# A three-layer feature-interaction kernel: layer 0's full tiles are made ahead, their low parts by adding DMAs, in place of four steps of the ring

## The chip, the core and the metric

The kernel runs on one core of a Trainium2 chip. The metric is the device time of one launch in microseconds (us). The engines are TensorE (PE in the profile, PEld for its weight loads), VectorE (DVE), ScalarE (ACT), GpSimd (POOL) and SyncE (SP, which here only issues DMAs). Each runs its own list of instructions in order and waits on semaphores for the others.

## The reference

`x` is (512, 39, 16) in float32: batch 512, 39 fields, 16 chunks. For every chunk d independently, three layers:

```python
h = x                                   # (512, 39, 16)
for i, (W, b) in enumerate(zip(Ws, bs)):
    Wr = W.reshape(39, Fk, 128)         # Fk = 39, then 64, 64
    z = jnp.einsum('bfd,bgd->bfgd', x, h)
    cur = relu(jnp.einsum('bfgd,fgl->bld', z, Wr) + b[None, :, None])
    if i != n - 1:
        h, direct = cur[:, :64], cur[:, 64:]
    else:
        direct = cur
    outs.append(direct)
return jnp.concatenate(outs, axis=1).sum(-1)     # (512, 256)
```

## The kernel before

Products lie with 128 (f, g) pairs on the partitions and the batch of 512 in the free dimension; 128 pairs are a **tile**. Layer 0 is folded by symmetry into 7 tiles (the last is a quarter one), layers 1 and 2 have 20 tiles each. Two tiles are a **group**, made by one VectorE multiplication `z = x * h` (`h` lies in PSUM as `x3p`, `h_in1`, `h_in2`).

TensorE takes a tile in one of two ways. A **native** tile is one float32 matmul with `wn`. A **split** tile is three faster float32r products: `wh*zh + wl*zh + wh*zl`. ScalarE rounds the product to `zh` (L468), and the low part `zl = z - zh` comes from GpSimd (L589) or from VectorE (L394). `MIX` says for each group how many tiles are split by VectorE, by GpSimd, or are native: `VV` is (2,0,0), `PP` is (0,2,0), `PN` is (0,1,1). A VV group is multiplied into `zv` in PSUM, ScalarE rounds it, and VectorE subtracts it one step later.

The work of one chunk is skewed over iterations. `STEPS` gives the 24 steps of iteration i in the order that all engines follow: steps 0 to 9 are layer 1 of chunk i, steps 10 to 13 the last four groups of layer 2 of chunk i-1, steps 14 to 17 layer 0 of chunk i+1 (17 is the quarter tile), and steps 18 to 23 the first six groups of layer 2 of chunk i. So step 18 needs `h_in2`, which ScalarE computes (`relu_out(1, ...)`, L478) from layer 1's sum after step 9, and step 0 of the next iteration needs `h_in1` from the sum after step 17 (`relu_out(0, ...)`). `LAG` says how many steps after the layer's last step ScalarE does this in its own list: `LAG[1] = 7` puts it ahead of rounding step 16. After rounding step 17 ScalarE copies the next chunk's `x3` into PSUM (`copy_x3`, L496).

A ring of eight slots (`RING`) holds the groups. VectorE may write a slot, and ScalarE its `zh`, once TensorE has used the group eight before (`group_used`). `xr` holds the rows of x that layer 0 multiplies, loaded in two DMAs for each chunk. Iteration -1 (layer 0 of chunk 0) and layers 1 and 2 of iteration 0 multiply with weights that still lie in the staging buffer, which is the second x buffer `xb[1]`.

Of the kernel before, what the change touches and what calls it, by code (L numbers as in the profile page):

```python
# [37 lines left out]
RING = 8  # L38

LAG = {0: 5, 1: 7, 2: 7}  # L40
# [4 lines left out]
VV, PP, PN, V1 = (2, 0, 0), (0, 2, 0), (0, 1, 1), (1, 0, 0)  # L45
PS = PP
MIX = {0: [VV, PN, PP, V1],
       1: [VV, PN, PP, PN, VV, PN, PP, PN, PN, PS],
# [14 lines left out]
assert len(STEPS) % RING == 0  # L63


def steps_of(i):

    if not isinstance(i, int):
        return list(range(len(STEPS)))
    return [s for s, (_, _, off) in enumerate(STEPS) if 0 <= i + off < D]  # L70
# [17 lines left out]
def tally(counts):  # L88
# [7 lines left out]
    each = sum(counts(*MIX[layer][g]) for layer, g, _ in STEPS)  # L96
# [36 lines left out]
SPLIT_GROUPS = {layer: sum(v + p > 0 for v, p, _ in MIX[layer]) for layer in MIX}  # L133

W2_TAIL_PARTS = TILES[2] // GROUP - TAIL + 1
W_PARTS = {layer: SPLIT_GROUPS[layer] + (layer > 0) for layer in MIX}
# [57 lines left out]
def cin_kernel(nc, x3_rows, xr_rows, x_rows, w0a, w0b, w1, w1n, w2, w2n, b, ident_dram, out):  # L194
    with ExitStack() as ctx:
# [16 lines left out]
        zh = sb("zh", [P, RING // 2 * 3, B], F32R)  # L212
# [18 lines left out]
        xr_in = [sem(f"xr_in{g}") for g in range(2)]  # L231
        xr_first = sem("xr_first")
# [4 lines left out]
        w0_folded, w0_native = sem("w0_folded"), sem("w0_native")  # L237
# [20 lines left out]
        def _(sp):  # L258
# [13 lines left out]
            def iteration(i, par):  # L272

                first, last = (i == 0, i == D - 2) if isinstance(i, int) else (False, False)
                if not (first or last):
                    sp.wait_ge(x3_ready, i + 2)
                    load_x3(i + 2)
                for q in range(x_loads):
                    g = max(XLOAD * q, XLOAD * q + 1, key=ORDER.index)
# [15 lines left out]
                if not last:  # L295
                    for q in range(2):
                        sp.wait_ge(z_made, groups_over(i, STEP[0, XLOAD * q + 1]))
                        load_shifted(i + 2, q)
# [52 lines left out]
        def _(dve):  # L351
            def make(i, s, par):
# [5 lines left out]
                if layer == 0 and isinstance(i, int) and i < 0 and g == 0:  # L358
                    dve.wait_ge(xr_first, 16)
                    dve.wait_ge(x3_ready, 1)  # L360
                elif layer == 0:
                    dve.wait_ge(xr_in[g // XLOAD], 16 * (i + 2))
                    if g == 0:
                        dve.wait_ge(x3_ready, i + 2)
                else:
# [3 lines left out]
                    if g == 0:  # L369
                        dve.wait_ge(h_ready[layer], 2 * (i + 1))  # L370
# [405 lines left out]
```

## Time and profile before

| | us |
|---|---|
| median of 3 runs | 567.96 (567.93 to 568.71) |
| the profiled execution, its own time | 569.13 |
| its span, first to last instruction | 567.3 |
| period of one iteration in the steady loop | 33.80 |

| engine | busy, share of the span |
|---|---|
| PE | 559.6 us, 99% |
| DVE | 534.4 us, 94% |
| POOL | 515.7 us, 91% |
| ACT | 389.5 us, 69% |

A busy TensorE says little by itself, as its matmuls are pipelined and their ends modelled: what it costs is read from the distance between starts. The granted clock is 1.00 throughout. The DMA engines are busy 58% of the time.

### The profile page before, as it was taken

The page shows a single profiled execution, that of the slowest core. Times are in us where ns is not written, and L with a number is a line of the kernel's source. Part 1 is how long each engine was busy: PE and PEld are TensorE (multiplying, and loading weights), DVE is VectorE, ACT ScalarE, POOL GpSimd, SP SyncE. Part 2 cuts the span into 40 slices and gives each one's busy share as a digit, 9 for nine tenths or more (in the row PEclk, how much of TensorE's full clock was granted, in tenths as well). Part 3 has the DMA queues.
Part 4 walks back from the last instruction along what each step waited for, and adds up shares of the span by engine and source line. Part 5 has one row for each costly group of instructions (what it writes and reads, how often), then busy time and mean ns, then how long its engine had stood idle before and what let it go on. Part 6 is the DMA issues. An engine that isn't in the chain of part 4 may idle for free.

```text
span 567.3 us, 7654 instructions
## 1 busy us (share of the span) xinstructions
PE 559.6 (99%) x2013; PEld 374.8 (66%) x2013; DVE 534.4 (94%) x484; ACT 389.5 (69%) x517; POOL 515.7 (91%) x336
## 2 busy tenths in 40 slices
PE   8999999999999999999999999999999999999997
PEld 3445676767666676776766667676676766666665
DVE  4679999999999999999999999999999999999984
ACT  2354786967769676776967768586776967667562
POOL 2287999999999999999999999999999999999984
PEclk9999999999999999999999999999999999999999
DMA  8995991937739185581937639194672918540001
GB/s 316 425 412 219 422 420 60 348 143 248 270 99 355 64 316 202 195 317 70 325 128 281 236 134 341 50 339 172 226 290 81 362 76 285 215 149 0 1 2 37
DMA packets 21103, 122.41 MB, mean 216 GB/s; under 512 B 2400, under 2 KB 3552, under 8 KB 8928
## 3 DMA queue, kind: packets, MB, share of 16 engines
q1 hardware_dynamic: 21088, 122.24, 57.6%
q8 instruction: 6, 0.10, 0.1%
q14 instruction: 9, 0.07, 0.0%
HBM read 121.70 MB, written 0.52 MB: 215 GB/s over the span
## 4 chain that ended last, share of the span: by engine, by line
PE 85%; DMA 5%; POOL 3%; issue 3%; ACT 2%; DVE 1%; SPq 0%; POOLq 0%; ACTq 0%; DVEq 0%
PE acc L689 85%; DMA xr<-in_xr_rows 5%; POOL zl L589 2%; POOL wl L576 1%; DVE z L381 1%; ACT zh L468 1%; ACT h_in L478 0%; POOL sum L603 0%; DVE zv L381 0%; ACT direct L482 0%; DVE sum L440 0%; ACT x3p L496 0%; POOL wh L570 0%; PE acc L727 0%; SPq L312 0%
## 5 line engine op out<-in xcount | busy, mean ns | idle before, releaser
L589 POOL TENSOR_TENSOR zl<-z,zh 128x512 fp32r<-128x512 f32 (+1 forms) x273 | 461.4, 1726 | 21.7 <-ACT zh L468 21.5
L381 DVE TENSOR_TENSOR z<-xb,h_in 128x1024 f32<-128x1024 f32 x259 | 306.2, 1215 | 11.8 <-issue 5.5
L468 ACT ACTIVATE zh<-z 128x512 fp32r<-128x512 f32 (+1 forms) x273 | 216.5, 798 | 109.3 <-DVE z L381 93.6
L689 PE MATMUL acc<-zh,wh 128*128 128x512 f32 x546 | 283.2, 523 | 1.5 <-POOL zl L589 1.2
L689 PE MATMUL acc<-zl,wh 128*128 128x512 f32 x531 | 209.2, 394 | 0.0
L689 PE MATMUL acc<-zh,wl 128*128 128x512 f32 x500 | 196.9, 394 | 0.0
L689 PE MATMUL acc<-z,wn 128*128 128x512 f32 x334 | 170.3, 591 | 0.0
L689 PEld LDWEIGHTS acc<-zh,wh 128*128 128x128 f32 x546 | 102.6, 188 | 69.9 <-issue 39.8
L689 PEld LDWEIGHTS acc<-zh,wl 128*128 128x128 f32 x500 | 94.1, 188 | 53.7 <-issue 40.6
L689 PEld LDWEIGHTS acc<-zl,wh 128*128 128x128 f32 x531 | 99.6, 188 | 22.9
L468 ACT ACTIVATE zh<-zv 128x1024 fp32r<-128x1024 f32 (+1 forms) x91 | 87.2, 958 | 38.6 <-DVE zv L381 36.4
L394 DVE TENSOR_TENSOR zl<-zv,zh 128x1024 fp32r<-128x1024 f32 x76 | 93.1, 1225 | 0.5
L381 DVE TENSOR_TENSOR zv<-xb,h_in 128x1024 f32<-128x1024 f32 x61 | 74.7, 1224 | 0.0
L689 PEld LDWEIGHTS acc<-z,wn 128*128 128x128 f32 x334 | 62.7, 188 | 13.9
L381 DVE TENSOR_TENSOR z<-xr,x3p 128x1024 f32<-128x1024 f32 (+1 forms) x34 | 40.7, 1199 | 3.8 <-DMA xr<-in_xr_rows 3.7
L478 ACT ACTIVATE h_in<-acc,bias 64x512 f32<-64x512 f32 x62 | 40.2, 649 | 1.7 <-PE acc L689 0.5
L689 PE MATMUL acc<-z,xb 128*128 128x512 f32 (+2 forms) x78 | 35.1, 601 | 1.5 <-DVE xb L416 1.2
L576 POOL TENSOR_TENSOR wl<-xb,wh 128x128 fp32r<-128x128 f32 (+1 forms) x23 | 12.5, 578 | 22.0 <-ACT wh L456 21.8
L381 DVE TENSOR_TENSOR zv<-xr,x3p 128x1024 f32<-128x1024 f32 (+1 forms) x30 | 28.7, 957 | 0.1
L689 PEld LDWEIGHTS acc<-z,xb 128*128 128x128 f32 (+2 forms) x78 | 14.2, 189 | 21.7 <-issue 19.7
L482 ACT ACTIVATE direct<-acc,bias 64x512 f32<-64x512 f32 x30 | 20.6, 687 | 0.8
L603 POOL TENSOR_TENSOR sum<-sum,direct 128x512 f32<-128x512 f32 x15 | 19.5, 1299 | 0.0
(36 smaller groups left out, 84.9 us busy)
## 6 DMA issues: line engine op xcount, KB each, us to landing
xb<-in_x_rows SPq DMA_DIRECT2D x80, 1024.0 KB, 6.3
xr<-in_xr_rows SPq DMA_DIRECT2D x15, 1024.0 KB, 5.4
xr<-in_xr_rows SPq DMA_DIRECT2D x16, 768.0 KB, 4.6
x<-in_x_rows SPq DMA_DIRECT2D x16, 256.0 KB, 3.2
xb<-in_w SPq DMA_DIRECT2D x2, 768.0 KB, 12.3
xr<-in_xr_rows SPq DMA_DIRECT2D x2, 512.0 KB, 5.4
xb<-in_w SPq DMA_DIRECT2D x2, 512.0 KB, 10.5
xb<-in_w0a SPq DMA_DIRECT2D x1, 448.0 KB, 5.3
```

The costliest lines, as they stand in the source:

```text
L381: dve.tensor_tensor(to, xs[0:rw, t0:t0 + n, :], h[layer][0:rw, :].unsqueeze(1).to_broadcast([rw, n, B]), ALU.mult).then_inc(z_made, 1)
L394: dve.tensor_tensor(zl[0:rw, slot, :, :], zv[0:rw, :, :], zh[0:rw, zh_at(slot):zh_at(slot) + 2, :].bitcast(F32), ALU.subtract).then_inc(ve ...
L468: act.activation(zh[0:rw, zh_at(slot):zh_at(slot) + k, :], src, ACT.Copy).then_inc(zh_ready, 1)
L478: act.activation(h[layer + 1][half * H:(half + 1) * H, :], acc[layer][0:H, :], ACT.Relu, bias=bias[0:H, layer:layer + 1]).then_inc(h_ready ...
L482: act.activation(direct, acc[layer][H:L, :], ACT.Relu, bias=bias[H:L, layer:layer + 1]).then_inc(acc_read[layer], 1)
L576: pool.tensor_tensor(wl[:, at:at + many, :], stage[:, s0:s0 + many, :], wh[:, at:at + many, :].bitcast(F32), ALU.subtract).then_inc(w_spli ...
L589: pool.tensor_tensor(zl[0:rw, slot, 0:p, :], z[0:rw, slot, 0:p, :], hi.bitcast(F32), ALU.subtract).then_inc(pool_split, 1)
L603: pool.tensor_tensor(sum01[:], sum01[:], direct01[:], ALU.add).then_inc(added01, 1)
L689: mm = pe.matmul(into[:], w, zz, start=first and k == order[0] and m == 0, stop=last and k == order[-1] and m == len(terms) - 1)
```

## The change

- Layer 0's six full tiles (steps 14, 15, 16) leave the ring from iteration 1 on. Each pair of tiles is now an **early group** k = 0, 1, 2. VectorE multiplies it in place in `xr` (`make_early`), ScalarE writes `zh_early` (rounded) and `zl_early` (the same times -1), and GpSimd issues a DMA that adds `xr` onto `zl_early` (`add_early`), which leaves the low part. TensorE does three products for each tile (`early_group`). Two buffers take turns.
- `MADE_AFTER`, `ADDED_AFTER` and `USED_AT` say at which steps: k = 0 is made after step 19 for the chunk after next, added after step 21, used after step 4 of the next iteration; k = 1 is made after step 1, added after 2, used after 12; k = 2 is made after 10, added after 11, used ahead of 17.
- An iteration of the loop has 21 ring steps (0 to 13 and 17 to 23), the ring has seven slots, and `LAG[1]` becomes 9, which is step 18.
- Group 8 of layer 1 (step 9) goes from PN to PP: one native tile becomes a split one, by GpSimd.
- In iteration 0 layer 0 is native, from the staging buffer, whose first parts become free only when its products are used; so the first loads of x for chunk 1 wait for that.
- `xr` is loaded in four DMAs for each chunk, each after the adding DMA has read the old rows.

```diff
-RING = 8
-LAG = {0: 5, 1: 7, 2: 7}
+RING = 7
+LAG = {0: 5, 1: 9, 2: 7}
...
-MIX = {0: [VV, PN, PP, V1],
-       1: [VV, PN, PP, PN, VV, PN, PP, PN, PN, PS],
+MIX = {0: [EARLY, EARLY, EARLY, V1],
+       1: [VV, PN, PP, PN, VV, PN, PP, PN, PP, PS],
...
+MADE_AFTER = {19: 0, 1: 1, 10: 2}
+ADDED_AFTER = {21: 0, 2: 1, 11: 2}
+USED_AT = {4: 0, 12: 1, 17: 2}
...
+            def make_early(i, k):
+                d = i + 2 if k == 0 else i + 1
+                pair = xr[:, GROUP * k:GROUP * (k + 1), :]
+                dve.wait_ge(xr_in[k], 16 * (d + 1))
...
+                dve.tensor_tensor(pair, pair, h[0][:].unsqueeze(1).to_broadcast([P, GROUP, B]),
+                                  ALU.mult).then_inc(early_made, 1)
...
+            def round_early(i, k, par):
...
+                act.wait_ge(early_made, n + 1)
+                act.activation(zh_early[:, at, :, :], pair, ACT.Copy).then_inc(early_rounded, 1)
+                act.activation(zl_early[:, at, :, :], pair, ACT.Copy, scale=-1.0).then_inc(early_rounded, 1)
...
+            def add_early(i, k, par):
+                at = early_buffer(par, k, True)
+                pool.dma_start(zl_early[:, at, :, :].bitcast(F32), xr[:, GROUP * k:GROUP * (k + 1), :],
+                               accum_op=ALU.add).then_inc(early_in[at], 16)
...
+            def early_group(i, k, par):
...
+                pe.wait_ge(early_rounded, 2 * early_of(i, k, False) + 2)
+                pe.wait_ge(early_in[at], 16 * early_count(i, par, k))
+                for m in range(GROUP):
+                    t, hi = GROUP * k + m, zh_early[:, at, m, :]
+                    pe.matmul(acc[0][:], wh_early[:, t, :], hi, start=t == 0, stop=False)
+                    pe.matmul(acc[0][:], wl_early[:, t, :], hi, start=False, stop=False)
+                    mm = pe.matmul(acc[0][:], wh_early[:, t, :], zl_early[:, at, m, :], start=False, stop=False)
...
+                if first:
+                    for g in range(4):
+                        sp.wait_ge(z_made, groups_over(0, STEP[0, g]))
+                        load_shifted(2, g)
...
-                    if first and q == 0:
-                        sp.wait_ge(w0_native, sum(ly == 0 for ly, _ in NATIVE))
+                    if first and q < 3:
                         sp.wait_ge(w_split[0], W_PARTS[0])
-                        sp.wait_ge(group_used, groups_over(-1, C_LAST))
-                    elif first and q < 3:
                         sp.wait_ge(w_split[1], W_PARTS[1])
-                        sp.wait_ge(group_used, groups_over(0, A_LAST))
+                        sp.wait_ge(group_used, groups_over(0, C_LAST if q < 2 else A_LAST))
```

**Place 1, around step 18.** ScalarE's list before, from rounding step 15 to the copy of `x3`. `zh<-z` and `zh<-zv` round a group, `h_in` and `direct` are the relu of layer 1, `x3p<-x` is the copy; a register row carries a wait.

```order
L466 REGISTER_ALU [waits group_used]
L468 ACTIVATE zh<-z 128x512 [waits z_made]
L474 REGISTER_ALU [waits group_used]
L478 ACTIVATE h_in<-acc,bias 64x512 [waits z_made,added01]
L478 ACTIVATE h_in<-acc,bias 64x512
L482 ACTIVATE direct<-acc,bias 64x512
L466 REGISTER_ALU [waits group_used]
L468 ACTIVATE zh<-z 128x1024 [waits z_made]
L466 REGISTER_ALU [waits group_used]
L468 ACTIVATE zh<-zv 128x512 [waits z_made]
L493 ISA
L496 ACTIVATE x3p<-x 128x512 [waits z_made,x3_in]
```

ScalarE's list now, from rounding step 17 (`zh<-zv 128x512`) to rounding step 18.

```order
L525 ACTIVATE zh<-zv 128x512 [waits z_made]
L560 ISA
L563 ACTIVATE x3p<-x 128x512 [waits z_made,x3_in]
L541 REGISTER_ALU [waits group_used]
L545 ACTIVATE h_in<-acc,bias 64x512 [waits z_made,added01]
L545 ACTIVATE h_in<-acc,bias 64x512
L549 ACTIVATE direct<-acc,bias 64x512
L523 REGISTER_ALU [waits group_used]
L525 ACTIVATE zh<-z 128x1024 [waits z_made]
```

The relu that writes `h_in2` stood ahead of steps 16 and 17 and now stands behind step 17 and the copy of `x3`.

VectorE's list now, from step 17 (`zv<-xr,x3p 128x512`) to the early group behind step 19; `zh<-zv,zh 32x512` is the low part of the quarter tile.

```order
L419 TENSOR_TENSOR zv<-xr,x3p 128x512 [waits vect_split]
L423 REGISTER_ALU [waits h2_ready,x_in1_0]
L424 TENSOR_TENSOR z<-xb,h_in 128x1024 [waits group_used]
L443 REGISTER_ALU
L446 TENSOR_TENSOR zh<-zv,zh 32x512 [waits zh_ready]
L423 REGISTER_ALU [waits x_in1_0]
L424 TENSOR_TENSOR z<-xb,h_in 128x1024 [waits group_used]
L432 ISA
L435 TENSOR_TENSOR xr<-xr,x3p 128x1024 [waits x3_ready,xr_in0]
```

As before, nothing stands between the multiplication of step 17 and that of step 18, which waits for `h2_ready`.

**Place 2, around step 20.** ScalarE's list before, from rounding step 19 to rounding step 20; `direct` is here the relu of layer 2.

```order
L466 REGISTER_ALU [waits group_used]
L468 ACTIVATE zh<-z 128x512 [waits z_made]
L488 REGISTER_ALU [waits group_used]
L489 ACTIVATE direct<-acc,bias 128x512 [waits added2]
L466 REGISTER_ALU [waits group_used]
L468 ACTIVATE zh<-zv 128x1024 [waits z_made]
```

The same stretch now.

```order
L525 ACTIVATE zh<-z 128x512 [waits z_made]
L532 ISA
L533 REGISTER_ALU [waits early_used]
L534 ACTIVATE zh_early<-xr 128x1024 [waits early_made]
L535 ACTIVATE zl_early<-xr 128x1024
L556 ACTIVATE direct<-acc,bias 128x512 [waits added2,group_used]
L523 REGISTER_ALU [waits group_used]
L525 ACTIVATE zh<-zv 128x1024 [waits z_made]
```

Two activations of 128x1024 now stand between steps 19 and 20.

**Place 3, GpSimd at the start of an iteration.** Its list before, steps 1 to 3 (`sum` is the addition of layer 0 and 1's direct rows).

```order
L589 TENSOR_TENSOR zl<-z,zh 128x512 [waits zh_ready]
L600 REGISTER_ALU
L601 REGISTER_ALU [waits acc1_read]
L603 TENSOR_TENSOR sum<-sum,direct 128x512 [waits added01,acc0_read]
L587 REGISTER_ALU
L589 TENSOR_TENSOR zl<-z,zh 128x1024 [waits zh_ready]
```

The same steps now.

```order
L682 REGISTER_ALU [waits acc1_read]
L684 TENSOR_TENSOR sum<-sum,direct 128x512 [waits added01,acc0_read]
L691 ISA
L662 REGISTER_ALU [waits early_rounded]
L664 TENSOR_TENSOR zl<-z,zh 128x1024 [waits zh_ready]
L670 DMA zl_early<-xr 128x1024
```

Step 2's subtraction now also waits for the early group's two activations, and a DMA is issued behind it.

## Rows read from the trace of the kernel before

**Rows 1.** Busy time in one period: engines with busy us (instructions), clock, DMA share, GB/s.

```profile
201.30:235.10 33.80, 33.80 (x127) 23.52 (x126) 33.35 (x31) 24.93 (x33) 32.91 (x21) 1.00 0.59 217
```

**Rows 2.** Timeline of DVE over one period: start us, us, engine, line, operation, idle before.

```profile
201.30 1.23 DVE L381 TENSOR_TENSOR zv<-xr,x3p 128x1024 f32<-128x1024 f32 x1
...
203.62 1.23 DVE L394 TENSOR_TENSOR zl<-zv,zh 128x1024 fp32r<-128x1024 f32 x1
204.76 1.21 DVE L381 TENSOR_TENSOR z<-xr,x3p 128x1024 f32<-128x1024 f32 x1
205.88 0.69 DVE L381 TENSOR_TENSOR zv<-xr,x3p 128x512 f32<-128x512 f32 x1
206.48 1.22 DVE L381 TENSOR_TENSOR z<-xb,h_in 128x1024 f32<-128x1024 f32 x1
208.12 0.68 DVE L391 TENSOR_TENSOR zh<-zv,zh 32x512 fp32r<-32x512 f32 x1 [0.42 <-ACT zh L468]
...
235.10 1.23 DVE L381 TENSOR_TENSOR zv<-xr,x3p 128x1024 f32<-128x1024 f32 x1
```

**Rows 3.** Timeline of ACT in the same period, steps 16 to 20.

```profile
206.40 1.06 ACT L468 ACTIVATE zh<-z 128x1024 fp32r<-128x1024 f32 x1
207.48 0.60 ACT L468 ACTIVATE zh<-zv 128x512 fp32r<-128x512 f32 x1
...
210.62 0.67 ACT L489 ACTIVATE direct<-acc,bias 128x512 f32<-128x512 f32 x1
211.22 1.03 ACT L468 ACTIVATE zh<-zv 128x1024 fp32r<-128x1024 f32 x1
```

**Rows 4.** Who waited for whom from 200 to 270 us: total us, times, longest.

```profile
PEld acc L689 <- POOL zl L589: 1.8, 6, 0.4
POOL zl L589 <- ACT zh L468: 1.8, 4, 0.7
DVE zh L391 <- ACT zh L468: 0.8, 2, 0.4
```

**Rows 5.** Timeline of PE: a native tile (x2), and two float32r products.

```profile
203.86 1.02 PE L689 MATMUL acc<-z,wn 128*128 128x512 f32 x2
...
204.96 0.40 PE L689 MATMUL acc<-zh,wl 128*128 128x512 f32 x1
205.19 0.40 PE L689 MATMUL acc<-zl,wh 128*128 128x512 f32 x1
```

**Rows 6.** Groups by line and form: count, busy us, mean ns, idle before.

```profile
L589 POOL TENSOR_TENSOR zl<-z,zh 128x1024 fp32r<-128x1024 f32 x106 | 254.1, 2404 | 18.2 <-ACT zh L468 18.0
L589 POOL TENSOR_TENSOR zl<-z,zh 128x512 fp32r<-128x512 f32 x167 | 212.8, 1295 | 3.5 <-ACT zh L468 3.5
```

**Rows 7.** Timeline of all engines in iteration 0, steps 17 and 18.

```profile
35.50 0.69 DVE L381 TENSOR_TENSOR zv<-xr,x3p 128x512 f32<-128x512 f32 x1
...
36.64 0.58 ACT L468 ACTIVATE zh<-zv 128x512 fp32r<-128x512 f32 x1
...
37.12 0.60 ACT L496 ACTIVATE x3p<-x 128x512 f32<-128x512 f32 x1
37.64 1.32 ACT L478 ACTIVATE h_in<-acc,bias 64x512 f32<-64x512 f32 x2
39.04 1.22 DVE L381 TENSOR_TENSOR z<-xb,h_in 128x1024 f32<-128x1024 f32 x1 [2.86 <-issue]
```

**Rows 8.** DMA issues: count, KB each, median us from issue to landing.

```profile
xb<-in_x_rows SPq DMA_DIRECT2D x80, 1024.0 KB, 6.3
...
x<-in_x_rows SPq DMA_DIRECT2D x16, 256.0 KB, 3.2
```

**Rows 9.** Timeline of SP: the issue of one DMA.

```profile
1.18 0.42 SPq L310 DMA_DIRECT2D xr<-in_xr_rows  x1
```

**Rows 10.** Timeline of PE in iteration 0: layer 0's first product, layer 2's native tiles.

```profile
35.95 0.80 PE L689 MATMUL acc<-zh,wh 128*128 128x512 f32 x1
...
41.44 10.46 PE L689 MATMUL acc<-z,xb 128*128 128x512 f32 x24
```

More of the change, by code:

```diff
@@ L62, with early_of, early_buffer, early_count @@
 STEADY = 1
-assert len(STEPS) % RING == 0
+EARLY_GROUPS = 3
+EARLY_TILES = EARLY_GROUPS * GROUP
+IN_RING = [s for s, (layer, g, _) in enumerate(STEPS) if MIX[layer][g] is not EARLY]
+assert len(IN_RING) % RING == 0
+MADE_AFTER = {19: 0, 1: 1, 10: 2}
+ADDED_AFTER = {21: 0, 2: 1, 11: 2}
+USED_AT = {4: 0, 12: 1, 17: 2}
+def early_of(i, k, made):
+    return EARLY_GROUPS * (i if made and k == 0 else i - 1) + k
+def early_buffer(par, k, made):
+    return par if (k == 1 or (made and k == 0)) else 1 - par
+def early_count(i, par, k):
+    return (early_of(i, k, False) - early_buffer(par, k, False)) // 2 + 1
+def early_due(i, k, made):
+    if not isinstance(i, int):
+        return True
+    return 0 <= i <= D - 3 if made and k == 0 else 1 <= i <= D - 2
 def steps_of(i):
     if not isinstance(i, int):
-        return list(range(len(STEPS)))
-    return [s for s, (_, _, off) in enumerate(STEPS) if 0 <= i + off < D]
+        return IN_RING
+    return [s for s, (_, _, off) in enumerate(STEPS) if 0 <= i + off < D and (i < 1 or s in IN_RING)]
 def tiles_of(layer, g):
@@ L95, in tally @@
             at[i, s] = total
-    each = sum(counts(*MIX[layer][g]) for layer, g, _ in STEPS)
+    each = sum(counts(*MIX[STEPS[s][0]][STEPS[s][1]]) for s in IN_RING)
     def after(i, s):
@@ L132 @@
 NATIVE_OF = {layer: [t for ly, t in NATIVE if ly == layer] for layer in MIX}
-SPLIT_GROUPS = {layer: sum(v + p > 0 for v, p, _ in MIX[layer]) for layer in MIX}
+SPLIT_GROUPS = {layer: sum(v + p > 0 for v, p, _ in MIX[layer]) for layer in (1, 2)}
+W0_ROUNDED = 2
 W2_TAIL_PARTS = TILES[2] // GROUP - TAIL + 1
-W_PARTS = {layer: SPLIT_GROUPS[layer] + (layer > 0) for layer in MIX}
+W_PARTS = {0: 2, 1: SPLIT_GROUPS[1] + 1, 2: SPLIT_GROUPS[2] + 1}
 WIDE = XLOAD * GROUP
@@ L294, in iteration @@
                     load_x(i + 1, 1 - par, q)
[L295 to L298, printed above, removed]
+                if not (first or last):
+                    early_landed(i, 1, par)
+                    load_shifted(i + 2, 1)
+                    sp.wait_ge(z_made, groups_over(i, C_LAST))
+                    load_shifted(i + 2, 3)
+                    early_landed(i, 2, par)
+                    load_shifted(i + 2, 2)
             def load_weights(layer, w, t0, t1, landed):
@@ L357, in make @@
                 over = groups_over(i, s)
[L358 to L362, printed above, removed]
+                if layer == 0:
+                    dve.wait_ge(xr_in[g], 16 * (i + 2))
                     if g == 0:
@@ L370, in make @@
                         dve.wait_ge(h_ready[layer], 2 * (i + 1))
+                t0 = GROUP * g
+                xs = xr if layer == 0 else xb[(par + off) % 2]
                 if v:
@@ L518, in _ @@
             act.wait_ge(w0_folded, 2)
-            round_weights(0, range(4))
-            for layer, t in NATIVE:
-                if layer == 0:
-                    act.activation(wn[:, NATIVE[0, t], :], stage[:, stage_at(0, t), :], ACT.Copy).then_inc(w0_native, 1)
+            whole = stage[:, stage_at(0, 0):stage_at(0, EARLY_TILES), :]
+            act.activation(wh_early[:], whole, ACT.Copy).then_inc(w_rounded, 1)
+            round_weights(0, (3,))
             act.wait_ge(bias_in, 16)
@@ L658, in group @@
                         pe.wait_ge(w2_in, 16 * len(W2_HALVES))
-                elif number and i == 0 and layer == 0:
-                    pe.wait_ge(w_split[0], W_PARTS[0])
-                    pe.wait_ge(w0_native, sum(ly == 0 for ly, _ in NATIVE))
                 order = [*range(v + p, n), *range(v + p)]
```

170 lines of the change are left out of this document (104 added, 66 removed).

## The prediction

> **What bounds the kernel now.** I read the busy time in one period of the steady loop first, then VectorE's timeline over that period, then who waits for whom. A period is 33.80 us, and TensorE, VectorE and GpSimd are all nearly full in it: 33.80, 33.35 and 32.91 us busy, ScalarE 24.93 [rows 1]. Three full engines can't all be the bound, so the waits decide. TensorE waits for GpSimd (1.8 us in 70), GpSimd for ScalarE (1.8 us), VectorE for ScalarE (0.8 us, the low part of the quarter tile in step 17) [rows 4]. ScalarE is far from full and runs directly behind VectorE. VectorE never waits for TensorE, so the ring of eight is not what holds it. VectorE is therefore the bound: its 29 operations stand shoulder to shoulder, one each 1.12 to 1.19 us, and the only gap is 0.42 us ahead of the quarter tile's low part [rows 2]. TensorE comes right behind. A float32r product costs 0.23 us from start to start (204.96 to 205.19), and a native tile 1.10 - 0.23 = 0.87 us (203.86 to 204.96, less the product between) [rows 5]. In a period that is 104 x 0.23 + 11 x 0.87 = 33.5 us.
>
> What matters is thus the loop VectorE -> ScalarE -> VectorE: each place where VectorE needs something that ScalarE can only make from VectorE's last product costs the full latency of ScalarE's list.
>
> **The change, by engine, for one period.**
>
> TensorE: layer 0 has 16 products and one native tile before, 19 and none after; step 9 gains three products and loses a native tile. 110 x 0.23 + 9 x 0.87 = 33.1 us, so 0.4 us less.
>
> GpSimd: it loses the subtractions of steps 15 (one tile) and 16 (two), and step 9 grows from one tile to two. Net two single tiles, 2 x 1.30 [rows 6]; 32.9 - 2.6 = 30.3 us. It gains three issues of an adding DMA. No row shows such an issue by GpSimd. The nearest are SyncE's issue, 0.42 us [rows 9], and GpSimd's own operations, 1.30 and 2.40 us [rows 6]; I take 1.3, as it is GpSimd's own smallest step, and 0.42 and 2.40 as ends. 30.3 + 3.9 = 34.2 us.
>
> VectorE: it loses the subtraction of step 14, 1.14 us [rows 2]. The three early groups are still multiplied, in `xr`. Its work without waits is 33.80 - 0.42 - 1.15 = 32.2 us. If nothing else happened, TensorE would be the bound at 33.1 us.
>
> ScalarE: six activations of two tiles come (about 6 x 1.07), three roundings go (2 x 1.06 + 0.6), step 9 gains 0.4: 24.9 + 6.4 - 2.7 + 0.4 = 29.0 us. It is not full, but where the new ones stand costs VectorE.
>
> **First wait, ahead of step 18: 2.6 us.** VectorE's step 18 needs `h_in2`. Before, ScalarE wrote it ahead of rounding step 16, and step 18 started 0.60 us after step 17, without a gap [rows 2]. Now ScalarE's list is: round step 17, copy `x3`, relu for `h_in2`. All three are behind VectorE's step 17, and VectorE has nothing between steps 17 and 18 (place 1). The kernel before shows exactly this order once, in iteration 0: from the start of step 17's rounding to the start of step 18 it is 39.04 - 36.64 = 2.40 us, and VectorE sits idle for 2.86 [rows 7]; ScalarE was late by 0.4 there. With 0.08 us from VectorE's end to ScalarE's start, and the 0.09 by which operations of VectorE overlap, step 18 starts 2.57 us later than without the wait. The 0.42 of before goes, as step 17 is rounded by then.
>
> **Second wait, in step 20: 1.7 us.** Behind step 19 VectorE makes early group 0, then steps 20 and 21, and wants to subtract step 20, 2.2 us after the early group's end. ScalarE must first do the two early activations (2 x 1.08, the distance between two such starts), layer 2's relu (0.60) and the rounding of step 20 (1.03) [rows 3]: with two hops 3.95 us. 3.95 - 2.2 = 1.7.
>
> **Third wait, in step 4: 0.5 us.** Walked in the same way from step 18 at 0: early group 1 is made by 16.3 us, ScalarE has it done at 18.5, rounds step 2 until 19.55, step 3 until 20.2, step 4 until 21.2. VectorE wants step 4's subtraction at 20.7. Early group 2 costs nothing: step 10, the only VV group near, is rounded ahead of it.
>
> **GpSimd's part: 0.1 us.** ScalarE's relu for `h_in2` also waits for TensorE's step 9. GpSimd's step 2 starts at 19.6 on this clock (it waits for ScalarE's step 2), and up to step 9 it has four operations on two tiles, three on one and a DMA issue: 4 x 2.36 + 3 x 1.23 + 1.3, until 34.0. TensorE's step 9 is through 1.6 us later, at 35.7; ScalarE comes to the relu at 37.0 - 1.4 = 35.6. So an issue of 1.3 us costs 0.1, one of 0.42 nothing, one of 2.40 costs 1.2.
> By the Trainium skill's page "DMA: Bandwidth & Descriptors", section "Latency and other measured facts", the emission by GpSimd takes about 1 us; by that estimate this term is zero and the time 1 us lower.
>
> Sum: 32.2 + 2.57 + 1.7 + 0.5 + 0.1 = 37.1 us for a period, against 33.8. The order of these waits in the list is certain; that they add and don't overlap follows from VectorE being idle in none of them for another reason.
>
> **What these waits hide.** TensorE (33.1) and GpSimd (34.2) have some 3 to 4 us of slack. The adding DMA with the least time is early group 2's: issued at about 35 to 36, its group is used ahead of step 17 at about 42.5, and 3 us more pass before `h_in1` is late for step 0. Such a transfer of 512 KB isn't in the trace; loads of 256 KB and 1 MB land in 3.2 and 6.3 us [rows 8]. Either end fits into 9 us, so it costs nothing. Three times 512 KB on DMA engines that are 59% busy [rows 1] fit too. The ring of seven is free as well: the tightest case is step 13, which needs step 6 used, with about 1 us left. SyncE now waits for the added groups ahead of reloading `xr`; these rows are needed most of a period later.
>
> **Start.** In iteration 0 layer 0 is native: TensorE's step 17 ends at 35.95 + 6 x 0.87 + 0.6 = 41.8 in place of 41.44 [rows 10]. Only then is x for chunk 1 loaded. It lands between 3.2 and 6.3 us after its issue [rows 8], so step 0 of iteration 1 starts between 45.4 and 48.6. In turn step 18 of iteration 0 comes earlier, at about 37.4, as nothing is rounded there. From step 0 to the next step 18 there are 37.1 - 11.6 = 25.5 us (11.6 from step 18 to step 0 by the same walk, the second wait in it), so that one comes at 70.9 to 74.1; before, it was at 206.48 - 4 x 33.80 = 71.3 [rows 2]. -0.4 to +2.8; I take +2, towards the 1 MB row.
>
> **End.** In the last chunk's layer 1 step 9 is now GpSimd's with two tiles, 1.1 us more on the chain to the last layer; TensorE's list is also a little further behind VectorE's. 0 to +2, I take +1.5.
>
> **Sum.** From iteration 1's step 18 to iteration 14's are 13 periods: 13 x 3.3 = 42.9. With 2 + 1.5 it is +46.4 on the profiled execution's 569.13, so 615.5. The median of the runs stands 1.2 lower than that execution: **614.3 us**.
>
> **The rivals.**
>
> *Waits that share cover* (12%). ScalarE's lateness in one place may move work out of another, so that only the first wait counts in full. Then a period is 32.2 + 2.57 = 34.8 us: 13 x 1.0 + 3.5 = +16.5, 584 us; with half of the others, 599. Against it: each wait starts with ScalarE idle.
>
> *The adding DMAs land late* (10%). If the landing of early group 2 takes over about 9 us, TensorE reaches step 17 late, `h_in1` is late, and each microsecond more costs 13. With 11 us it is 640. GpSimd's operations keep 1.30 and 2.40 us beside a VectorE that is 99% busy [rows 1, 6], which speaks against VectorE shutting GpSimd out.
> The Trainium skill's page "SBUF — State Buffer", section "SBUF: two separate sides", states a rule that would bring this about: GpSimd can't write a DMA's descriptors while VectorE runs an operation that takes the port both share. VectorE's multiplications here have one operand in PSUM, so I expect the rule not to apply.
>
> *Faster* (4%). TensorE is the bound at 33.1 us, and VectorE runs far enough ahead that its waits lie in slack. 13 x -0.7, +1 at the ends: 559 us. The point from which it decides is VectorE's sum: below 33.1 us with its waits it would be so. VectorE has 0.9 us of slack for waits, and the first alone takes 2.6 out of it with a row to show for it.
>
> *No change* (1%): only by cancellation, if the first wait were 1.6 us shorter and the others nothing.
>
> **How the numbers follow.** The forecast has 73%, with its own range 606 to 628: the low end with the issue at 0.42 us (-1.3), start and end at their low bounds (-3.9) and 3 off for the walk; the high end with an issue of 2.40 us (+14). The 8-in-10 range leaves out the faster case, the pure form of the first rival and most of the second: 594 to 632. A measurement of this kernel can tell about 0.2% from no change. Faster by over 0.2%: 4%; within: 1%; slower: 95%.
>
> **What would show it.** Right: a period near 37.1 us; VectorE idle some 2.5 us ahead of step 18 in every iteration, ended by ScalarE's relu, and some 1.7 us ahead of the subtraction of step 20; TensorE no longer full; GpSimd's idle time ended by ScalarE. Wrong: VectorE without gaps (then the faster case), TensorE waiting for the adding DMAs (second rival), or GpSimd full, with issues far over 1.3 us.

## The result: 621.3 us, 9.4% slower than the kernel before

| | before | after |
|---|---|---|
| median | 568.3 us (567.9 to 569.5) | 621.3 us (620.8 to 623.8) |
| span of the profiled execution | 567.3 us | 619.1 us |

The ratio is 1.094, 95% interval 1.090 to 1.097. Forecast were 614.3 us, range 594 to 632.

The page of the profile after, its engines, and the two DMA queues and issues of which the prediction spoke:

```profile
span 619.1 us, 7854 instructions
...
PE 570.2 (92%) x2038; PEld 380.2 (61%) x2038; DVE 517.3 (84%) x468; ACT 432.9 (70%) x552; POOL 515.6 (83%) x346
...
q1 hardware_dynamic: 25552, 122.17, 57.1%
q0 software_dynamic: 6048, 22.02, 18.0%
...
xb<-in_x_rows SPq DMA_DIRECT2D x80, 1024.0 KB, 8.4
...
zl_early<-xr POOLq DMA_DIRECT2D x42, 512.0 KB, 10.0
```

No engine is full any more: VectorE fell from 94% to 84%. The adding DMAs (the queue "software_dynamic") need 10.0 us from issue to landing. The 1 MB loads of x beside them need 8.4 us, where they needed 6.3 [rows 8].

Busy time of two periods, from one start of step 18 to the next, in the form of [rows 1]:

```profile
224.28:261.43 37.15, 34.22 (x131) 23.64 (x129) 32.25 (x30) 28.21 (x36) 33.07 (x22) 1.00 0.81 240
261.43:299.83 38.40, 35.70 (x131) 24.90 (x129) 32.34 (x30) 28.20 (x36) 33.05 (x22) 0.96 0.80 231
```

The first is what most periods look like, 37.15 us against 33.80: ten of the thirteen lie between 36.64 and 37.54 us. The second is one of three long ones (38.50, 38.40 and 38.49 us), with TensorE's clock at 0.96. VectorE's timeline over the first, only the rows with a wait:

```profile
224.28 1.22 DVE L424 TENSOR_TENSOR z<-xb,h_in 128x1024 f32<-128x1024 f32 x1 [2.92 <-ACT h_in L545]
...
232.30 1.23 DVE L449 TENSOR_TENSOR zl<-zv,zh 128x1024 fp32r<-128x1024 f32 x1 [1.43 <-ACT zh L525]
...
238.53 1.23 DVE L449 TENSOR_TENSOR zl<-zv,zh 128x1024 fp32r<-128x1024 f32 x1 [0.49 <-ACT zh L525]
...
261.43 1.22 DVE L424 TENSOR_TENSOR z<-xb,h_in 128x1024 f32<-128x1024 f32 x1 [2.91 <-ACT h_in L545]
```

Three waits for ScalarE: 2.92 us ahead of step 18, 1.43 us ahead of the subtraction of step 20, 0.49 us ahead of the subtraction of step 0. With VectorE's 32.25 us of work they are the period (37.1 of 37.15). The gap of 0.42 us of [rows 2] is gone. In the long period the wait at step 0 is larger, 0.73 and 0.92 us in two places.

Where the 51.8 us between the spans lie: the first step 18 of the steady loop starts at 74.11 us (before: 71.27), which is +2.8; the 13 periods up to 560.61 (before: 511.27) have a mean of 37.42 us, +46.5; what is left behind them is 58.5 us in place of 56.0, +2.5.

Why the third wait is there, read backwards in the timelines of TensorE, ScalarE and GpSimd of the same period:

```profile
221.82 1.15 POOL L670 DMA_DIRECT2D zl_early<-xr  x1
...
231.89 0.51 PE L785 MATMUL acc<-zh_early,wh_early 128*128 128x512 f32 x1 [2.08 <-DMA zl_early<-xr]
...
233.81 1.33 ACT L545 ACTIVATE h_in<-acc,bias 64x512 f32<-64x512 f32 x2 [1.02 <-PE acc L772]
```

The add of early group 2 is issued at 221.82. TensorE would start that group at 229.81 and waits until 231.89; so 8.0 us are free for the transfer, and it takes 10.1. ScalarE then waits 1.02 us for layer 0's sum before it can write `h_in1`, and the rounding of step 0 stands behind that relu.

### The profile page after: what moved, and what is told of

The parts are those of the page before. It is cut to its first block, busy times and chain, and to the rows that moved or that the text cites. A ratio compares the mean times of both kernels' runs of the same rounds, so it can differ in the third digit from the quotient of the medians.

```text
span 619.1 us, 7854 instructions
## 1 busy us (share of the span) xinstructions
PE 570.2 (92%) x2038; PEld 380.2 (61%) x2038; DVE 517.3 (84%) x468; ACT 432.9 (70%) x552; POOL 515.6 (83%) x346
## 3 DMA queue, kind: packets, MB, share of 16 engines
q1 hardware_dynamic: 25552, 122.17, 57.1%
q0 software_dynamic: 6048, 22.02, 18.0%
## 4 chain that ended last, share of the span: by engine, by line
issue 27%; POOL 22%; PE 17%; DMA 13%; DVE 12%; ACT 6%; DVEq 0%; POOLq 0%; SPq 0%; ACTq 0%
POOL zl L664 17%; PE acc L772 14%; DMA zl_early<-xr 11%; DVE z L424 7%; ACT zh L525 3%; DVE xr L435 3%; POOL zl_early L670 2%; DVE zv L419 2%; POOL sum L677 1%; ACT zl_early L535 1%; DMA xr<-in_xr_rows 1%; PE acc L785 1%; POOL sum L684 1%; ACT h_in L545 1%; DMA xb<-in_x_rows 1%
## 5 line engine op out<-in xcount | busy, mean ns | idle before, releaser
L664 POOL TENSOR_TENSOR zl<-z,zh 128x512 fp32r<-128x512 f32 (+1 forms) x243 | 436.0, 1945 | 66.0 <-ACT zh L525 65.5
L772 PE MATMUL acc<-zh,wh 128*128 128x512 f32 x485 | 247.4, 515 | 16.3 <-POOL zl L664 15.0
L772 PE MATMUL acc<-zl,wh 128*128 128x512 f32 x471 | 185.7, 394 | 0.0
L772 PE MATMUL acc<-zh,wl 128*128 128x512 f32 x440 | 173.3, 394 | 0.0
L772 PE MATMUL acc<-z,wn 128*128 128x512 f32 x274 | 139.7, 591 | 0.0
L534 ACT ACTIVATE zh_early<-xr 128x1024 fp32r<-128x1024 f32 x42 | 44.5, 1060 | 34.3 <-DVE xr L435 33.0
L785 PE MATMUL acc<-zh_early,wh_early 128*128 128x512 f32 x84 | 35.6, 423 | 27.2 <-DMA zl_early<-xr 27.2
L435 DVE TENSOR_TENSOR xr<-xr,x3p 128x1024 f32<-128x1024 f32 x42 | 51.0, 1214 | 0.0
L670 POOL DMA_DIRECT2D zl_early<-xr x42 | 40.6, 968 | 9.3 <-ACT zl_early L535 9.3
L535 ACT ACTIVATE zl_early<-xr 128x1024 fp32r<-128x1024 f32 x42 | 43.8, 1043 | 0.0
```

Of the source, the lines that this page charges most:

```text
L435: dve.tensor_tensor(pair, pair, h[0][:].unsqueeze(1).to_broadcast([P, GROUP, B]), ALU.mult).then_inc(early_made, 1)
L534: act.activation(zh_early[:, at, :, :], pair, ACT.Copy).then_inc(early_rounded, 1)
L535: act.activation(zl_early[:, at, :, :], pair, ACT.Copy, scale=-1.0).then_inc(early_rounded, 1)
L664: pool.tensor_tensor(zl[0:rw, slot, 0:p, :], z[0:rw, slot, 0:p, :], hi.bitcast(F32), ALU.subtract).then_inc(pool_split, 1)
L670: pool.dma_start(zl_early[:, at, :, :].bitcast(F32), xr[:, GROUP * k:GROUP * (k + 1), :], accum_op=ALU.add).then_inc(early_in[at], 16)
L772: mm = pe.matmul(into[:], w, zz, start=first and k == order[0] and m == 0, stop=last and k == order[-1] and m == len(terms) - 1)
```

## The experiments

The theory (A): the period is VectorE's work plus its waits for ScalarE, each made by what now stands ahead in ScalarE's list; the adds cost nothing. Its main rival (B): the adds, landing late, are what costs. A third (C) came up on the way: the waits of VectorE that one sees are only the slack of a longer loop through ScalarE, GpSimd and TensorE.

**The first wait alone, in the kernel before.** Only the relu for step 18's input moves, to where the change puts it.

```diff
-LAG = {0: 5, 1: 7, 2: 7}
+LAG = {0: 5, 1: 9, 2: 7}
```

> The kernel before with one number changed: the relu that writes h_in2 stands behind step 17 and the copy of x3, as in the changed kernel. Theory (the first wait is paid in full by a VectorE that has nothing between steps 17 and 18): from step 17's start to step 18's start 3.5 us as in iteration 0 of before, in place of 0.6, and the 0.42 us ahead of the quarter tile's low part goes; +2.5 us in 14 iterations, so about 603 us, with VectorE idle some 2.9 us ahead of step 18 in every iteration. Rival (the wait shares cover with others, or lies in slack): 568 to 580 us.

606.9 us, ratio 1.069 (1.068 to 1.071). VectorE's timeline; the same row comes back every 36.63 us:

```profile
183.03 1.22 DVE L381 TENSOR_TENSOR z<-xb,h_in 128x1024 f32<-128x1024 f32 x1 [3.03 <-ACT h_in L478]
...
219.66 1.22 DVE L381 TENSOR_TENSOR z<-xb,h_in 128x1024 f32<-128x1024 f32 x1 [3.03 <-ACT h_in L478]
```

A one-line edit brings 39 us of the 53. The relu's place in ScalarE's list is enough for most of the loss. In the changed kernel it is not the only thing that holds step 18, as the run with the relu one step earlier shows below.

**The adding DMAs taken out of the changed kernel.** The low parts of layer 0's full tiles are left out (`zl_early` stays the negated product); the products on TensorE stay. GpSimd's wait ahead of each issue goes too, and the reload of `xr` waits for ScalarE instead.

```diff
-                        pool.wait_ge(early_rounded, 2 * early_of(i, ADDED_AFTER[s], True) + 2)
...
-                        add_early(i, ADDED_AFTER[s], par)
...
-                pe.wait_ge(early_in[at], 16 * early_count(i, par, k))
```

> The changed kernel without the adding DMAs: nobody issues or awaits them, and the reload of xr waits for ScalarE's reading. It leaves out the low parts of layer 0's full tiles. Theory (the first two waits are the bound, the landing of the adds costs only in the four long periods of 38.4 us): about 615 us, TensorE without its wait ahead of early group 2 and its clock at 1.00 throughout. Rival (the adds carry the slowdown): below 600 us.

606.3 us, ratio 1.068 (1.066 to 1.070): 15 us less than with them, where 6 had been expected. The period is 36.41 us each time, and two waits are left:

```profile
217.95 1.22 DVE L424 TENSOR_TENSOR z<-xb,h_in 128x1024 f32<-128x1024 f32 x1 [2.69 <-ACT h_in L545]
225.97 1.23 DVE L449 TENSOR_TENSOR zl<-zv,zh 128x1024 fp32r<-128x1024 f32 x1 [1.44 <-ACT zh L525]
```

So the adds do cost: 1.0 us a period in the mean, and 1.8 us ahead of the loop (its first step 18 starts at 72.28 in place of 74.11). In a usual period it is the third wait (0.49) and 0.23 more ahead of step 18 (37.15 - 36.41 = 0.74); the rest comes from the long periods. B thus has a part, up to 15 of the 53 us. How much of it is late landing is asked below.

**The second wait taken away.** Early group 0 is made after step 20, so its two activations stand behind step 20's rounding.

```diff
-MADE_AFTER = {19: 0, 1: 1, 10: 2}
+MADE_AFTER = {20: 0, 1: 1, 10: 2}
```

> The changed kernel with early group 0 made after step 20 in place of 19, so that ScalarE rounds step 20 ahead of the two early activations. Theory: the 1.43 us ahead of step 20's subtraction goes in every iteration, but the relu for h_in1, which now waits for TensorE's step 17 and so for the adding DMA of early group 2, becomes late for step 0: a gain of only about 0.5 us a period, about 614 us, and a new wait of about 1 us at step 0. Rival (nothing stands behind the second wait): 13 x 1.4, about 602 us.

622.5 us, ratio 1.096 (1.094 to 1.098): nothing gained. And without the adds (the same part left out as above):

> Both: early group 0 after step 20 and no adding DMAs (the same low parts left out). Theory: what took the second wait's place is gone too, so the two gains together are more than their sum: 13 x 1.45 less than without the adds alone, about 596 us. Rival (the late relu for h_in1 has another cause than the adds' landing): no more than the sum of the two single gains, above 606 us.

613.7 us, ratio 1.080 (1.078 to 1.082): 7 us slower than without the move. VectorE's timeline of this kernel, and a stretch of TensorE's:

```profile
222.29 1.22 DVE L424 TENSOR_TENSOR z<-xb,h_in 128x1024 f32<-128x1024 f32 x1 [3.07 <-ACT h_in L545]
229.36 1.23 DVE L449 TENSOR_TENSOR zl<-zv,zh 128x1024 fp32r<-128x1024 f32 x1 [0.48 <-ACT zh L525]
233.22 1.23 DVE L419 TENSOR_TENSOR zv<-xb,h_in 128x1024 f32<-128x1024 f32 x1 [0.38 <-ACT h_in L545]
236.48 1.22 DVE L449 TENSOR_TENSOR zl<-zv,zh 128x1024 fp32r<-128x1024 f32 x1 [0.91 <-ACT zh L525]
...
237.37 0.51 PE L768 MATMUL acc<-zh,wh 128*128 128x512 f32 x1 [2.28 <-POOL zl L664]
...
241.10 0.63 PE L768 MATMUL acc<-zh,wl 128*128 128x512 f32 x1
241.53 0.63 PE L768 MATMUL acc<-zl,wh 128*128 128x512 f32 x1
```

The wait of 1.44 us has become 0.48, 0.38 and 0.91 us, and the one ahead of step 18 has grown from 2.69 to 3.07. TensorE waits 2.28 us for GpSimd, and after it its products stand 0.43 us apart for a while in place of 0.23: the lower clock, 1.2 GHz. A alone doesn't give this: as I had it, 596 us should have come.

**The relu one step earlier in ScalarE's list**, and in a second kernel also step 9 with one tile for GpSimd again.

```diff
-LAG = {0: 5, 1: 9, 2: 7}
+LAG = {0: 5, 1: 8, 2: 7}
```
```diff
-       1: [VV, PN, PP, PN, VV, PN, PP, PN, PP, PS],
+       1: [VV, PN, PP, PN, VV, PN, PP, PN, PN, PS],
```

> The changed kernel with LAG[1] = 8: ScalarE does the relu for h_in2 ahead of rounding step 17 and of copying x3. Theory: step 9 of layer 1 leaves TensorE only when the relu starts now (GpSimd's chain from step 2 to step 9 ends there), so the place in the list gains nothing: within 5 us of 621, and the relu's wait is now for TensorE. Rival (the first wait is a matter of ScalarE's order alone): 1.1 us a period, about 606 us.

> The same, and step 9 back to PN: GpSimd splits one tile less, so layer 1's sum is ready about 1 us earlier. Theory: now the earlier place pays, about 1 us in 13 periods against the changed kernel: about 608 us. Rival (TensorE's wait for GpSimd there has nothing to do with it): 621 us, as PN alone gives TensorE 0.2 us more a period.

622.6 us (ratio 1.096, 1.094 to 1.099) and 606.3 us (1.067, 1.065 to 1.069). One step earlier alone gains nothing, as TensorE's step 9 is not done by then. In `after_lag8` ScalarE comes to the relu in time and waits for the sum:

```profile
261.85 1.33 ACT L545 ACTIVATE h_in<-acc,bias 64x512 f32<-64x512 f32 x2 [1.32 <-PE acc L772]
```

VectorE's wait ahead of step 18 stays at 2.88 us. With one tile less for GpSimd it is 2.71, the third wait is gone, and the period is 36.31 us. The tile moved to GpSimd in step 9 is thus part of the loss, together with the relu's place; by itself it wasn't tried.

**Why the adds land late: small loads of x.** From chunk 2 on the loads bring 256 KB in place of 1 MB, and the later chunks multiply old rows.

```diff
-sp.dma_start(xb[par][:, wide * q:wide * (q + 1), :], x_rows[chunk, q, :, :, :])
+n = wide if isinstance(chunk, int) and chunk < 2 else 1
+sp.dma_start(xb[par][:, wide * q:wide * q + n, :], x_rows[chunk, q, :, 0:n, :])
```

> The changed kernel, but from chunk 2 on each load of x brings a quarter of its rows (256 KB in place of 1 MB); the products of later chunks use old rows. Theory (the adding DMAs land late because they share the DMA engines with x's loads): landing near 5 us in place of 10, TensorE no longer waits ahead of early group 2, the third wait and the clock's drops go, and the time is near that of the kernel without adds, about 608 us. Rival (an add of 512 KB takes 10 us by itself): landing near 10 us and about 620 us.

611.7 us, ratio 1.077 (1.075 to 1.078). The DMA issues of its page, ScalarE's relu for step 18, and VectorE's waits:

```profile
zl_early<-xr POOLq DMA_DIRECT2D x42, 512.0 KB, 5.5
...
219.49 1.33 ACT L546 ACTIVATE h_in<-acc,bias 64x512 f32<-64x512 f32 x2 [0.16 <-PE acc L773]
...
221.01 1.22 DVE L425 TENSOR_TENSOR z<-xb,h_in 128x1024 f32<-128x1024 f32 x1 [2.94 <-ACT h_in L546]
229.03 1.23 DVE L450 TENSOR_TENSOR zl<-zv,zh 128x1024 fp32r<-128x1024 f32 x1 [1.44 <-ACT zh L526]
```

The landing falls from 10.0 to 5.5 us, and the third wait goes. The adds are late because of the transfers beside them. Late landing costs about 10 us, the long periods in it (621.3 to 611.7).

The other 5 us, against 606.3 without adds, are not lateness. The wait ahead of step 18 is 2.94 us in place of 2.69, as the relu above waits for TensorE's sum; without adds it started directly behind the copy of `x3`. That sum hangs on GpSimd, for which TensorE waits 1.0 us earlier in the iteration, and which has three issues more and a wait ahead of each. Which of these makes the relu late wasn't tried. The price is 0.25 us a period, some 3 us, and the first step 18 of the loop starts 2 us later (74.23 against 72.28).

What is in flight at the moment of the issue counts, and not only the traffic of a period. In the period shown first, the three adds are issued at 221.82, 234.11 and 246.27 and land after 10.0, 11.2 and 6.2 us. Ahead of the first, SyncE had just issued a load of x (220.92) and one of `xr` (221.47). In `after_all_moved` below, the loads of x are 1 MB again and the DMA share is 0.77, yet the adds land after 6.2 us (median) and in the steady periods TensorE waits for none of them. There the next loads of `xr` are issued behind early group 2's add (at 217.50, the add at 215.73) and not ahead of it.

**Was VectorE's gap the bound of the kernel before?** There ScalarE's second half of the relu, which delays the quarter tile's rounding, is put behind that rounding.

```diff
+                    if s == C_LAST and not (number and i in (0, D - 1)) and not (number and i < 0):
+                        act.activation(direct01[H:L, :], acc[1][H:L, :], ACT.Relu,
+                                       bias=bias[H:L, 1:2]).then_inc(acc_read[1], 1)
```

> The kernel before with one activation moved: layer 1's direct half is written after rounding step 17 in place of directly behind h_in2. Theory (VectorE's loop with ScalarE is the bound, and its only gap is the 0.42 us behind this activation): the period falls from 33.80 to about 33.5 us, where TensorE's own 33.5 comes up, so 564 to 566 us. Rival (the gap is cover for TensorE, which is the bound already): 568 us.

567.5 us, ratio 0.999 (0.998 to 1.000): no difference to speak of. The gap of 0.42 us goes, one of 0.23 us ahead of step 20's subtraction comes, and the period stays at 33.8. So VectorE's gap was not what held the kernel. TensorE is the likely second bound: its matmuls wait for nothing in the period, and the relu for step 0 now waits 0.6 us for it. No run took work from TensorE alone, so that is not shown.

**Taking the substitutes away too.** Early group 0 after step 20 and layer 2's relu at step 21, without the adds (the same part left out) and with them:

```diff
-LAG = {0: 5, 1: 9, 2: 7}
+LAG = {0: 5, 1: 9, 2: 8}
...
-MADE_AFTER = {19: 0, 1: 1, 10: 2}
+MADE_AFTER = {20: 0, 1: 1, 10: 2}
```

> Early group 0 made behind step 20, no adding DMAs (the low parts of layer 0's full tiles are left out), and layer 2's relu moved in ScalarE's list from step 20 to step 21, behind step 20's rounding. With the relu at step 20 the same kernel took 613.72 us, a period of 37.2 us, and that relu waited for TensorE 21.5 us in 14 iterations. Theory 'the relu's place': with it behind the rounding, VectorE's second wait goes without a substitute; the period is the 36.41 us of the kernel without adding DMAs less its second wait of 1.44 us, 35.0 us, and the time 606.3 - 14 x 1.4 = 587 us (582 to 593). Rival 'TensorE's list': TensorE is the late one, whoever asks; the wait moves to the next thing that needs a TensorE sum (step 20's product from layer 2's last sum, or step 18) and the time is 600 to 614 us.

> The same two moves (early group 0 made behind step 20, layer 2's relu at step 21) with the adding DMAs in place; everything is computed. Theory 'the relu's place': 0.6 to 1.4 us less a period than the 622.5 us with the first move alone, 603 to 614 us. Rival 'TensorE's list' (late by the adding DMA of early group 2): 617 to 626 us, with VectorE's waits shifted to steps 0 and 18 and TensorE waiting 2 us for the adding DMA as before.

604.7 us (1.063, 1.061 to 1.065) and 619.2 us (1.090, 1.087 to 1.092). Without adds, 1.6 us in all is gained on the kernel that has both waits, though the wait in step 20 is gone altogether:

```profile
218.52 1.22 DVE L424 TENSOR_TENSOR z<-xb,h_in 128x1024 f32<-128x1024 f32 x1 [2.94 <-ACT h_in L545]
...
231.85 1.22 DVE L449 TENSOR_TENSOR zl<-zv,zh 128x1024 fp32r<-128x1024 f32 x1 [0.91 <-ACT zh L525]
```

1.44 us went; 0.91 came at step 0 and 0.25 ahead of step 18. The theory "the relu's place" fell.

Now all moves in one kernel, with nothing left out:

```diff
-LAG = {0: 5, 1: 9, 2: 7}
+LAG = {0: 5, 1: 8, 2: 8}
...
-       1: [VV, PN, PP, PN, VV, PN, PP, PN, PP, PS],
+       1: [VV, PN, PP, PN, VV, PN, PP, PN, PN, PS],
...
-MADE_AFTER = {19: 0, 1: 1, 10: 2}
+MADE_AFTER = {20: 0, 1: 1, 9: 2}
```

> All moves at once, everything is computed: the relu for step 18's input one step earlier in ScalarE's list and step 9 with one tile for GpSimd again (these two alone gave 606.3 us and a period of 36.31 us, with waits of 2.71 us ahead of step 18 and 1.31 us in step 20), early group 0 made behind step 20 with layer 2's relu at step 21, and early group 2 made one step earlier. Theory 'the waits of ScalarE's list add and each can be taken away by itself': the 1.3 us goes too, a period of 35.0 us, 588 us (583 to 594). Rival 'TensorE's list': 600 to 612 us. Either way not faster than the kernel before (568 us), since the wait ahead of step 18 stays.

605.5 us, ratio 1.065 (1.063 to 1.067), again a period of 36.3 us:

```profile
213.29 1.22 DVE L449 TENSOR_TENSOR zl<-zv,zh 128x1024 fp32r<-128x1024 f32 x1 [1.32 <-ACT zh L525]
...
219.13 1.22 DVE L424 TENSOR_TENSOR z<-xb,h_in 128x1024 f32<-128x1024 f32 x1 [1.74 <-ACT h_in L545]
...
232.33 1.23 DVE L449 TENSOR_TENSOR zl<-zv,zh 128x1024 fp32r<-128x1024 f32 x1 [0.92 <-ACT zh L525]
```

The waits are in other places, and their sum is the same: 1.32 + 1.74 + 0.92 = 3.98 here, 2.71 + 1.31 = 4.02 with the two moves alone. Something else sets the period. The timelines of ScalarE, GpSimd and TensorE of this kernel show a chain that hardly stops (ScalarE's row at 246.67 is used further below):

```profile
229.67 1.58 ACT L525 ACTIVATE zh<-z 128x1024 fp32r<-128x1024 f32 x2
...
230.82 2.38 POOL L664 TENSOR_TENSOR zl<-z,zh 128x1024 fp32r<-128x1024 f32 x1 [0.91 <-ACT zh L525]
...
238.19 2.37 POOL L664 TENSOR_TENSOR zl<-z,zh 128x1024 fp32r<-128x1024 f32 x1
...
240.61 0.51 PE L772 MATMUL acc<-zh,wh 128*128 128x512 f32 x1 [0.94 <-POOL zl L664]
...
246.67 1.06 ACT L534 ACTIVATE zh_early<-xr 128x1024 fp32r<-128x1024 f32 x1 [1.08 <-PE acc L787]
...
253.94 1.33 ACT L545 ACTIVATE h_in<-acc,bias 64x512 f32<-64x512 f32 x2 [0.16 <-PE acc L772]
255.45 1.22 DVE L424 TENSOR_TENSOR z<-xb,h_in 128x1024 f32<-128x1024 f32 x1 [1.74 <-ACT h_in L545]
```

From step 18 (219.13) it takes 11.7 us until step 22 is rounded: VectorE's products of steps 18 to 20 (4.3 us), then ScalarE without a gap; GpSimd then works without a gap, 9.7 us, until step 2's subtraction is done (240.56); TensorE waits for that one and then runs through to step 9, 13.3 us; the relu adds 1.5 us, and step 18 starts at 255.45. Sum: 36.3 us. This is C.

The last run takes one tile out of GpSimd's piece, step 2's, and leaves VectorE's work as it is. (The expectation on record calls the two joints steps 2 and "4 to 6"; by the order of GpSimd's list they are steps 22 and 2. The times in it are right.)

```diff
-       1: [VV, PN, PP, PN, VV, PN, PP, PN, PN, PS],
+       1: [VV, PN, PN, PN, VV, PN, PP, PN, PN, PS],
```

> The kernel with all moves (605.49 us, period 36.32 us), and step 2 of layer 1 with one tile for GpSimd and one native in place of two for GpSimd. VectorE's work is the same. Theory 'one loop through three engines': a period is step 18's product on VectorE, then ScalarE without a gap until step 2 is rounded (219.13 to 230.82, 11.7 us), GpSimd without a gap until its subtraction of step 4 to 6 (230.82 to 240.6, 9.8 us), TensorE without a gap through step 9 (240.6 to 253.9, 13.3 us), and the relu for step 18 (1.5 us). One split tile less on GpSimd's piece takes 1.08 us out of it, 0.4 out of ScalarE's rounding, and may add 0.2 on TensorE: a period of 35.0 to 35.5 us, all of it out of VectorE's wait ahead of step 18 (1.74 us), 588 to 596 us. Rival 'VectorE's waits add, each set by ScalarE's list alone': nothing on ScalarE's list ahead of the relu for step 18 is late, the waits of 1.3, 1.74 and 0.92 us stay, 603 to 607 us. Rival 'TensorE's own list': it is full with the native tile, 606 to 610 us.

595.3 us, ratio 1.048 (1.046 to 1.050), a period of 35.60 us:

```profile
235.40 1.28 POOL L664 TENSOR_TENSOR zl<-z,zh 128x512 fp32r<-128x512 f32 x1
...
243.29 1.06 ACT L534 ACTIVATE zh_early<-xr 128x1024 fp32r<-128x1024 f32 x1 [0.50 <-DVE xr L435]
...
246.23 1.23 DVE L449 TENSOR_TENSOR zl<-zv,zh 128x1024 fp32r<-128x1024 f32 x1 [0.72 <-ACT zh L525]
...
251.93 1.22 DVE L424 TENSOR_TENSOR z<-xb,h_in 128x1024 f32<-128x1024 f32 x1 [1.60 <-ACT h_in L545]
```

0.72 us a period, 10.2 us in all, by work taken from an engine for which VectorE never waits. TensorE's matmul no longer waits for step 2's subtraction. Both rivals (603 us and more) are out. I had expected a little more (35.0 to 35.5), and in another place: most of the gain shows ahead of step 10's subtraction (1.32 to 0.72), not ahead of step 18 (1.74 to 1.60). ScalarE's rows for early group 2 show why. In `after_all_moved` ScalarE waited there 1.08 us until TensorE had used the group in that buffer before (L787), and step 10's rounding stands behind it. Now TensorE is earlier, and ScalarE waits only for VectorE. So a wait of VectorE "for ScalarE" was in truth one for TensorE, and through it for GpSimd.

ScalarE's rounding of step 2 is 0.4 us shorter as well, so GpSimd's share isn't separated to the last tenth. With 1.08 us taken out and 0.72 gained, another bound stands close behind. Read backwards from 251.93, this trace shows a path through ScalarE and VectorE alone, with no wait for TensorE or GpSimd in it; no run tried it.

None of the kernels beats the one before.

## Why the prediction was right, and where not

**The bound of before.** "VectorE is therefore the bound, TensorE comes right behind": removing VectorE's gap gave nothing, so VectorE alone was not the bound. The order of the two stays open.

**Work by engine.** VectorE 32.25 us (32.2 forecast), ScalarE 28.2 (29.0), GpSimd 33.1 (34.2). The issue of an adding DMA took 0.88 us of GpSimd (median), not 1.3. By the Trainium skill's page "DMA: Bandwidth & Descriptors", section "Latency and other measured facts", the emission by GpSimd takes about 1 us; the trace agrees with that better than with my 1.3.

**First wait.** 2.92 us in place of 2.57, and 0.42 of before gone, as forecast. Put alone into the kernel before, it costs 39 us. Right in place and cause, and 0.35 too small: the stretch that I took as 2.40 us from iteration 0 takes 2.65 in `before_lag9` (217.01 to 219.66) and 2.88 here (258.55 to 261.43).

**Second wait.** 1.43 us in place of 1.7, in step 20, behind the activations of the early group, as forecast. What failed is the sentence that these waits add. They add up to the period in the trace, as they must, but the second one has no price of its own: taken away, it gave 0.15 us a period without the adds (36.41 to 36.26, 606.3 to 604.7 us) and none to 0.2 with them (621.3 to 622.5, and 619.2 with layer 2's relu moved too), because the chain ScalarE, GpSimd, TensorE of about 36.3 us lies right behind. The "GpSimd's part" of the prediction follows the same chain and put it 0.1 us behind the relu; the adds' issues move the relu by 0.2 us (it starts 0.75 us after the copy of `x3` with them, 0.54 without). Its error was to give it a term of the sum and not to see that it caps what the other terms can give back.

**Third wait.** 0.5 us forecast in step 4, from the activations of early group 1. 0.49 us came, but in step 0, from the adds: the right number for a wrong reason. Without adds there is no third wait in step 4 at all.

**The adds.** This step failed: "either end fits into 9 us, so it costs nothing". The 9 us were about right: 8.0 until TensorE wants the group, and 1.6 more until VectorE feels it (TensorE waits 2.08, VectorE 0.49). But the landing takes 10.1. My ends, 3.2 and 6.3 us, came from loads measured at a DMA share of 0.59; the share is now 0.81 [rows 1 against the row above], and the 1 MB load itself went to 8.4. Late landing cost about 10 us. TensorE waiting for the adding DMAs is the sign that the prediction named for its second rival, and it came in every period; that rival had the mechanism and about the price. GpSimd shows no stall, neither at the issue (0.88 us) nor behind it, where its operations start as far apart as without adds (2.35 us for two tiles). With smaller loads beside them the adds land in 5.5 us: the transfers beside them explain the delay. The rule of "SBUF: two separate sides" on the Trainium skill's page "SBUF — State Buffer" isn't needed for it.

**Ends.** +2.8 at the start (2 forecast, at most 2.8) and +2.5 at the end (1.5 forecast, at most 2): the first lies at its upper bound and the second above it.

**The sum.** 37.1 us for a period, and 37.11 came in the mean of the ten usual ones; 37.42 in the mean of all, since three periods run at 38.4 to 38.5. That is 4 of the 7 us that were missing; the ends are 2, and the rest is that the median lies 0.3 us above the profiled execution, where I had taken 1.2 off. The close agreement in the usual period is partly luck: the first wait was taken 0.35 too small and the second 0.27 too large, and the late adds (0.49), priced at nothing, stand in the place of the third wait in step 4 (0.5).

## What to carry to other kernels

In a loop of engines that wait for one another, a wait seen on the busiest engine says where to look, not what its removal gives. Walk the chain once round, from one start of a step to the next, and take the shortest slack of the neighbours as the cap. Then cut work on the engine that never stops in that walk, even where it isn't the one with the gaps.

Read a DMA's time from issue to landing at the load that the change itself will bring, and beside the transfers that will be in flight at that moment. Here the same 512 KB landed in 10 us or in 6, by where the issue stood in the period.

## What the runs showed of the hardware that I had not expected

**TensorE's clock falls after some waits.** In a long period of the changed kernel, granted clock 0.51 from 268.89 to 272.38 and 1.00 in the same stretch of the period before, 231.89 to 235.40 (busy time in these stretches, columns as above):

```profile
268.89:272.38 3.49, 3.49 (x9) 2.73 (x10) 2.94 (x3) 1.22 (x3) 2.38 (x3) 0.51 0.71 205
231.89:235.40 3.51, 3.51 (x15) 2.74 (x16) 3.10 (x3) 2.44 (x5) 2.54 (x3) 1.00 0.65 188
```

9 matmuls in place of 15. TensorE had waited for the add before both, 1.93 and 2.08 us, so the wait's length alone doesn't decide. The kernel without adds and with early group 0 moved has a mean granted clock of 0.969, and waits of 2.2 to 2.3 us on TensorE. The one with quarter loads waits at most 1.8 us for an add and has 1.00 in its profiled execution (0.993 in the lowest of the others). What such a wait costs is thus not told by its length: the period with the fall, after the shorter wait, is 1.25 us longer than the one without it.

**An adding DMA is dear for the DMA engines.** By the two queue rows of the first fence, 22.02 MB take 18.0% of their time and 122.17 MB of plain loads 57.1%: 0.82% against 0.47% a MB, 1.75 times as much. Its packets are also smaller (3.6 KB against 4.8 KB in the mean), so what the adding itself costs isn't separated.
